# A table of PSUM banks for a ring of seven, and an inverse moved from VectorE to GpSimd

### Which function is being tuned?

```python
q = (x @ Wq + bq).reshape(b, s, h, dh)          # b=2, s=1024, h=16, dh=8
k = (x @ Wk + bk).reshape(b, s, h, dh)
v = (x @ Wv + bv).reshape(b, s, h, dh)
lam = exp((lq1 * lk1).sum(-1)) - exp((lq2 * lk2).sum(-1)) + 0.8
scores = einsum('bihd,bjhd->bhij', q, k) * dh ** -0.5 * lam[None, :, None, None]
attn = softmax(scores, axis=-1)
out = einsum('bhij,bjhd->bihd', attn, v)
mean, var = out.mean(axis=(1, 3), keepdims=True), out.var(axis=(1, 3), keepdims=True)
normed = (out - mean) * rsqrt(var + EPS) * gn_w + gn_b
y = normed.reshape(b, s, d) @ Wo + bo
x = layernorm(x + y)
```

### What was edited?

The ring is replaced by two written tables of banks (and one for the units that follow the outputs' turning). Both banks of every pair of maxima are now neighbours in rising order, so each pair is one reduction over 1024 columns. A user waits for the last user of each of its own banks. The banks of the tail, of unit 14's output, of its last shift, and of the group norm change too. The inverse of the sums leaves VectorE's list of extra steps and becomes an element-wise power with -1 on GpSimd, at the head of the `normalise` that uses it.

```diff
-OUT_BANK = [7] * 14 + [6, 7]
+OUT_BANK = [7] * 14 + [0, 7]
-RING_BANKS = (1, 0, 6, 5, 4, 3, 2)
-TAIL_BANK = (2, 0, 4)
+TAIL_BANK = (1, 3, 5)
+PLAIN = "01 26, 34 50, 12 34, 56 10, 2 34 56, 12 30, 45 16, 23 45".split(", ")
+TURNED = "01 26, 34 50, 12 34, 56 02, 1 34 56, 01 2 43, 56 0 14, 23 56".split(", ")
+AFTER_TURNED = "01 23, 45 60".split(", ") + PLAIN[2:]
+
+def bank_users():
+    users = []
+    for i in range(TAIL):
+        u, kt = divmod(i, TILES)
+        turned = u - 1 in TURNS[0:2]
+        row = (TURNED if turned else AFTER_TURNED if u == 0 or u - 2 in TURNS[0:2] else PLAIN)[kt].split()
+        if kt == SHIFT_AT:
+            users.append(("shift", u + 1, 0, int(row.pop(0))))
+        users += [("max", i + M_AHEAD, a, int(bank)) for a, bank in enumerate(row.pop(0))]
+        if turned and kt in (O_TURN_AT, O_TURN_AT + 1):
+            users.append(("turn", TURNS.index(u - 1), kt - O_TURN_AT, int(row.pop(0))))
+        users += [("s", i, a, int(bank)) for a, bank in enumerate(row[0])]
+    return users
...
-        HALF_BANK, GN_BANK = (3, 4), (5, 4)
+        HALF_BANK, GN_BANK = (5, 6), (3, 4)
...
+        def banks_free(pe, *users):
+            needed = {}
+            for user in users:
+                name, count = released(BEFORE[user], BANK_OF[user])
+                needed[name] = max(count, needed.get(name, 0))
+            for name, count in needed.items():
+                pe.wait_ge(z[name], count)
...
             def normalise(u):
                 n = TURNS.index(u)
+                g.wait_ge(z["vst"], 6)
+                g.wait_ge(z["o_read"], 2 * n + 2)
+                g.tensor_tensor(o_inv[:], o_split[:, :, DH:3 * (DH + 1):DH + 1], neg_one[:].unsqueeze(2).broadcast_to([P, 16, 3]), ALU.pow).then_inc(z["o_inv"], 1)
                 g.wait_ge(z["o_inv"], n + 1)
...
-            def invert(u):
-                n = TURNS.index(u)
-                v.wait_ge(z["o_read"], 2 * n + 2)
-                if n:
-                    v.wait_ge(z["o_all"], 3 * n)
-                v.reciprocal(o_inv[:], o_split[:, :, DH:3 * (DH + 1):DH + 1]).then_inc(z["o_inv"], 1)
...
-                if ring_bank("max", b, 0) > ring_bank("max", b, 1):
-                    v.tensor_reduce(to, m_slot(b), AX.X, ALU.max, negate=True).then_inc(z["m_read"], 1)
-                else:
-                    v.tensor_reduce(to[:, 1:2], ps[:, 0, :], AX.X, ALU.max, negate=True)
-                    v.tensor_reduce(to[:, 0:1], ps[:, 6, :], AX.X, ALU.max, negate=True).then_inc(z["m_read"], 1)
+                v.tensor_reduce(neg_parts[:].rearrange("p r t c a -> p (r t c) a")[:, at, :], m_slot(b), AX.X, ALU.max,
+                                negate=True).then_inc(z["m_read"], 1)
```

More of the change, by code:

```diff
@@ L48 @@
 SLOTS = 3
-RAW_AT, SHIFT_AT, O_TURN_AT, INVERT_AT = 2, 4, 5, 10
+RAW_AT, SHIFT_AT, O_TURN_AT = 2, 4, 5
 V_LAG = 3
@@ L66 @@
 O_TURN_2_AT, O_TURN_3_AT = STEPS - 11, STEPS - 3
-RING_BANKS = (1, 0, 6, 5, 4, 3, 2)
-TAIL_BANK = (2, 0, 4)
[L71 to L85, removed]
+TAIL_BANK = (1, 3, 5)
[15 more added lines that the diff above has]
+    return users
+USERS = bank_users()
+BANK_OF = {user[0:3]: user[3] for user in USERS}
+LAST_USER, BEFORE = {}, {}
+for _user in USERS:
+    BEFORE[_user[0:3]] = LAST_USER.get(_user[3])
+    LAST_USER[_user[3]] = _user[0:3]
 def shift_bank(u):
-    return 6 if u in (0, UNITS - 1) else ring_bank("shift", u)
+    return 6 if u == 0 else 0 if u == UNITS - 1 else BANK_OF["shift", u, 0]
 LOAD_FROM, LOADS, PREPARE_FROM, PREPARE = 1, 3, 5, 4
@@ L148, in differential_attention @@
         o_inv = sb("o_inv", [P, 16, 3])
+        neg_one = sb("neg_one", [P, 16])
         o_all = sb("o_all", [P, TILES, PAIRS, 2, DH])
@@ L190, in m_slot @@
         def m_slot(b):
[L191 to L201, removed]
+            at = SLOT_BANK[b % SLOTS] if b < HEAD else BANK_OF["max", b, 0]
+            return ps[:, at:at + 2, :]
         def m_free(pe, b):
             if b >= HEAD:
-                ring_free(pe, "max", b, 2)
+                banks_free(pe, ("max", b, 0), ("max", b, 1))
             elif b >= SLOTS and (b - SLOTS) % 2 == 0:
@@ L210, in m_free, with released, last_read @@
                 pe.wait_ge(z["m_helped"], b - SLOTS + 1)
[L212 to L217, removed]
+        def released(user, bank):
+            if user is None:
+                return (("m_helped", HEAD - 2), ("m_helped", HEAD), ("m_over", HEAD), ("shiftT_sb", 1))[bank // 2]
+            kind, n, part = user
             return {"max": ("m_read", n - HEAD + 1), "s": ("e_done", 2 * n + part + 1), "shift": ("shiftT_sb", n + 1),
                     "turn": ("o_read", 2 * n + part + 1)}[kind]
[L221 to L231, removed]
+        def banks_free(pe, *users):
[5 more added lines that the diff above has]
+                pe.wait_ge(z[name], count)
+        def last_read(pe, *banks):
+            for bank in banks:
+                name, count = released(LAST_USER[bank], bank)
+                pe.wait_ge(z[name], count)
         @block.sync
@@ L310, in _ @@
             g.memset(neg_half[:], -0.5).then_inc(z["vst"], 1)
+            g.memset(neg_one[:], -1.0).then_inc(z["vst"], 1)
             g.wait_ge(z["k_minus"], 1)
@@ L447, in o_copy @@
                 at = slice(256 * part, 256 * part + 256)
-                nc.scalar.copy(o_split[:].rearrange("p x c -> p (x c)")[:, at], ps[:, ring_bank("turn", n, part), at]).then_inc(z["o_read"], 1)
+                nc.scalar.copy(o_split[:].rearrange("p x c -> p (x c)")[:, at], ps[:, BANK_OF["turn", n, part], at]).then_inc(z["o_read"], 1)
             for n in range(HELPED):
@@ L471, in _ @@
                     for a in range(2):
-                        nc.scalar.activation(e_ring[:, i % E_RING, a, :], ps[:, ring_bank("s", i, a), :], ACT.Exp).then_inc(z["e_done"], 1)
+                        nc.scalar.activation(e_ring[:, i % E_RING, a, :], ps[:, BANK_OF["s", i, a], :], ACT.Exp).then_inc(z["e_done"], 1)
                 else:
@@ L555, in _ @@
                     extras.setdefault(TILES * (u + 1), []).append((maximum, u))
-                if u - 1 in TURNS[0:2]:
-                    extras.setdefault(TILES * u + INVERT_AT + M_AHEAD - 2, []).append((invert, u - 1))
             for n in range(HELPED):
@@ L571, in _ @@
                 at = b % (TILES * M_RING)
-                to = neg_parts[:].rearrange("p r t c a -> p (r t c) a")[:, at, :]
-                if ring_bank("max", b, 0) > ring_bank("max", b, 1):
-                    v.tensor_reduce(to, m_slot(b), AX.X, ALU.max, negate=True).then_inc(z["m_read"], 1)
-                else:
-                    v.tensor_reduce(to[:, 1:2], ps[:, 0, :], AX.X, ALU.max, negate=True)
-                    v.tensor_reduce(to[:, 0:1], ps[:, 6, :], AX.X, ALU.max, negate=True).then_inc(z["m_read"], 1)
+                v.tensor_reduce(neg_parts[:].rearrange("p r t c a -> p (r t c) a")[:, at, :], m_slot(b), AX.X, ALU.max,
+                                negate=True).then_inc(z["m_read"], 1)
                 for step, u in extras.get(b, ()):
@@ L730, in maxima @@
                     rows = slice(HALF_ARRAY * a, HALF_ARRAY * a + HEAD_ROWS)
-                    m = mm(m_bank(b, a), q_stack[rows, pair, q0:q0 + P], k_stack[rows, pair, 512 * c:512 * c + 512], start=True, stop=not less)
+                    m = mm(m_slot(b)[:, a, :], q_stack[rows, pair, q0:q0 + P], k_stack[rows, pair, 512 * c:512 * c + 512], start=True, stop=not less)
                 if less:
@@ L735, in maxima @@
                         rows = slice(HALF_ARRAY * a, HALF_ARRAY * a + HEAD_ROWS)
-                        m = mm(m_bank(b, a), q_stack[rows, pair, q0:q0 + P], k_minus[rows, :], start=False, stop=True)
+                        m = mm(m_slot(b)[:, a, :], q_stack[rows, pair, q0:q0 + P], k_minus[rows, :], start=False, stop=True)
                 m.then_inc(z["m_ready"], 1)
@@ L745, in scores @@
                 if i < TAIL:
-                    ring_free(pe, "s", i, 2)
+                    banks_free(pe, ("s", i, 0), ("s", i, 1))
                 elif i < TAIL + 3:
-                    for a in range(2):
-                        bank_free(pe, TAIL_BANK[i - TAIL] + a)
+                    last_read(pe, TAIL_BANK[i - TAIL], TAIL_BANK[i - TAIL] + 1)
                 else:
@@ L753, in scores @@
                     rows = slice(HALF_ARRAY * a, HALF_ARRAY * a + HEAD_ROWS + 2)
-                    bank = ring_bank("s", i, a) if i < TAIL else TAIL_BANK[(i - TAIL) % 3] + a
+                    bank = BANK_OF["s", i, a] if i < TAIL else TAIL_BANK[(i - TAIL) % 3] + a
                     m = mm(ps[:, bank, :], k_stack[rows, pair, kt * P:(kt + 1) * P], q_stack[rows, pair, 512 * qc:512 * qc + 512], start=True, stop=True)
@@ L783, in o_turn @@
                 if n < 2:
-                    ring_free(pe, "turn", n, 1, part)
-                bank = ring_bank("turn", n, part) if n < 2 else OUT_BANK[TURNS[n]]
+                    banks_free(pe, ("turn", n, part))
```

(7 more changed lines are left out.)

### Where does the old version spend its time?

How to read it: one execution, slowest core, us unless ns; L and a number is a source line. 1 busy time by engine, 2 the same in 40 slices (tenths; PEclk the granted TensorE clock), 3 DMA queues, 4 the chain that set the end, 5 groups by cost and what they waited for, 6 DMA issues and landing times.

```text
span 285.0 us, 6557 instructions; the slowest of 8 cores (282.4 to 285.0 us)
## 1 busy us (share of the span) xinstructions
PE 265.1 (93%) x2318; PEld 122.5 (43%) x2324; DVE 228.8 (80%) x483; ACT 210.1 (74%) x464; POOL 76.0 (27%) x128
## 2 busy tenths in 40 slices
PE   6999899999999999999999999988977999999992
PEld 2433232222222322222223233445454567899991
DVE  0658799999999999999998960358799845988762
ACT  2648599999999999999999999413588934866420
POOL 8140000000031253133312500025377621522100
PEclk9999999999999999999999999999999999999998
DMA  6464214333773000000000000005600000298200
GB/s 160 123 228 140 78 47 132 118 113 98 207 186 97 2 4 2 1 3 4 0 3 1 4 3 1 2 0 106 209 3 2 0 3 0 19 265 273 79 0 18
DMA packets 19947, 19.50 MB, mean 68 GB/s; under 512 B 2936, under 2 KB 16904, under 8 KB 19912
## 3 DMA queue, kind: packets, MB, share of 16 engines
q1 hardware_dynamic: 18796, 18.43, 22.9%
q10 hardware_dynamic: 1120, 0.66, 0.9%
HBM read 15.70 MB, written 3.31 MB: 67 GB/s over the span
## 4 chain that ended last, share of the span: by engine, by line
PE 37%; DVE 32%; issue 18%; POOL 4%; DMA 3%; ACT 3%; SPq 1%; DVEq 0%; POOLq 0%
DVE neg_parts L574 18%; PE ps L776 7%; PE ps L755 4%; PE ps L731 3%; PE ps_w L1341 3%; DVE neg_parts L577 2%; DVE neg_parts L578 2%; PE ps L690 2%; PE ps_w L1325 2%; PE ps L698 2%; DVE probs L1192 2%; DMA w_attn<-in_w_attn 2%; PE ps_e L1759 2%; PE ps_w L1355 1%; DMA q_stack<-qk_rows 1%
## 5 line engine op out<-in xcount | busy, mean ns | idle before, releaser
L472 ACT ACTIVATE e_ring<-ps 128x512 f32<-128x512 f32 x228 | 123.8, 595 | 9.7 <-PE ps L755 7.6
L574 DVE TENSOR_REDUCE neg_parts<-ps 128x2 f32<-128x1024 f32 x99 | 115.5, 1216 | 2.6 <-PE ps L731 2.2
L776 PE MATMUL ps<-e_ring,v_stage 128*32 128x256 f32 x1024 | 81.2, 391 | 0.9 <-ACT o_raw L440 0.8
L755 PE MATMUL ps<-q_stack,k_stack 50*128 50x512 bf16 x256 | 49.7, 386 | 0.2
L731 PE MATMUL ps<-k_stack,q_stack 48*128 48x512 bf16 x256 | 48.5, 379 | 1.4 <-DMA q_stack<-qk_rows 0.9
L776 PEld LDWEIGHTS ps<-e_ring,v_stage 128*32 128x32 f32 x1024 | 20.5, 108 | 43.8 <-ACT e_ring L472 29.8
L755 PEld LDWEIGHTS ps<-q_stack,k_stack 50*128 50x128 bf16 x256 | 12.3, 92 | 50.8 <-ACT e_ring L472 27.0
L328 POOL CAST shift<-neg_top 128x8 bf16<-128x8 f32 x15 | 2.9, 191 | 109.7 <-DVE neg_top L542 96.4
L1593 ACT ACTIVATE silu<-ps_e 128x256 f32<-128x256 f32 x32 | 12.3, 385 | 14.6 <-PE ps_e L1746 14.5
L1124 ACT ACTIVATE probs<-probs,bias 128x256 f32<-128x256 f32 x32 | 15.9, 499 | 3.7 <-DVE bias L1199 3.6
L690 PE MATMUL ps<-warm 128*128 128x512 bf16 x59 | 16.8, 414 | 1.6 <-DVE warm L490 1.2
(11 more groups left out here) (229 smaller groups left out, 401.8 us busy)
## 6 DMA issues: line engine op xcount, KB each, us to landing
w_raw<-in_L_ffn_W_up SPq DMA_DIRECT2D x6, 512.0 KB, 8.4
share_all<-share_rows SPq DMA_DIRECT2D x6, 512.0 KB, 5.4
w_down<-in_L_ffn_W_down SPq DMA_DIRECT2D x4, 512.0 KB, 5.6
qk_rows<-parts SPq DMA_DIRECT2D x4, 384.0 KB, 3.1
k_stack<-qk_rows SPq DMA_DIRECT2D x14, 96.0 KB
q_stack<-qk_rows SPq DMA_DIRECT2D x14, 96.0 KB
qk_rows<-parts SPq DMA_DIRECT2D x4, 256.0 KB, 3.4
parts<-in_L_ffn_W_up SPq DMA_DIRECT2D x4, 256.0 KB, 5.8
```

The lines of the kernel that those rows point to most:

```text
L472: nc.scalar.activation(e_ring[:, i % E_RING, a, :], ps[:, ring_bank("s", i, a), :], ACT.Exp).then_inc(z["e_done"], 1)
L574: v.tensor_reduce(to, m_slot(b), AX.X, ALU.max, negate=True).then_inc(z["m_read"], 1)
L755: m = mm(ps[:, bank, :], k_stack[rows, pair, kt * P:(kt + 1) * P], q_stack[rows, pair, 512 * qc:512 * qc + 512], start=True, stop=True)
L776: m = mm(ps[row:row + 32, bank, at:at + 256].rearrange("p (t q) -> p t q", t=2), v_stage[:, kt, 2 * V_ORDER.index(pair) + a, :], e, start= ...
```

### What were the times without the change?

| | |
|---|---|
| time, median of 3 runs | 288.41 us |
| profiled execution, its own time | 286.77 us |
| its span on the slowest core | 285.0 us |
| PE busy | 265.1 us (93%) |
| DVE busy | 228.8 us (80%) |
| ACT busy | 210.1 us (74%) |
| POOL busy | 76.0 us (27%) |
| row maxima in one piece, L574 | 99, mean 1216 ns |
| exponentials, L472 | 228, mean 595 ns |

### What happened to the run time?

Run time went up by 1.7%.

| | before | after |
|---|---|---|
| median time, 6 runs each | 288.17 us | 293.32 us |
| profiled execution, its own time | 286.77 us | 293.15 us |
| span, slowest core | 285.0 us | 291.3 us |
| span, median core of each die | 283.7 and 283.7 us | 288.0 and 288.0 us |

The ratio after to before is 1.0169, 95% interval 1.0127 to 1.0211. The forecast was 288.5 us, range 286.3 to 290.3.

What follows compares the result with a forecast made beforehand. The attention loop was taken to run through VectorE, near balance with TensorE and ScalarE. 288.4 us less 1.4 gained plus 1.8 for a late GpSimd shift gave 288.8; forecast 288.5 us, range 286.3 to 290.3.

Steps and rivals of the forecast that it cites:

- GpSimd would be late: First power, right behind a shift on GpSimd: some 6.7 us against 5.2 us to spare, next shift about 1.8 us late.
- the sum: Attention stage's effect on kernel time: 288.4 - 1.4 + 1.8 = 288.8 us; likeliest time set a little below, at 288.5 us.
- lateness costs only itself: Late GpSimd shift in the attention loop: about 1.8 us, all on the loop, with no further cost counted.
- a way to 292 us: GpSimd's power takes 10 us with its strided operand, holds next shift back 5 us; slower by over 1%, chance 0.08.
- the unsplit maxima gain 0.85 us: VectorE in the attention loop: fourteen maxima no longer split in two, 0.06 us each, about 0.85 us in all.
- the reciprocals are worth 0.6 us: Two reciprocals of 0.44 us leave VectorE, in loops that TensorE's turnings lengthen already; 0.6 us counted.
- the 1.4 us of gain: VectorE time taken out of the attention loop, from unsplit maxima and removed reciprocals: about 1.4 us gained.
- the second power does no harm: Second power on GpSimd: no GpSimd shift behind it, ends before the last units' outputs need it.

### Why was the prediction wrong?

**Main cause.** The kernel became slower, 293.32 against 288.17 us (ratio 1.0169, 1.0127 to 1.0211), because the inverse of 48 columns as a power takes 8.07 us in one GpSimd instruction, and stands in GpSimd's queue ahead of the next unit's shift. That shift was 2.9 us late, once. TensorE idled for 2.91 us, its granted clock fell to half, and the next unit took 10.7 to 13.6 us, by core, in place of 9.33. With the power alone, on the old ring of banks, the ratio was 1.0138 (1.0069 to 1.0206) with the same late turning and the same slow unit; with the table alone the profiled execution took 287.17 us and both were absent; with the power cut in three parts over three units the ratio was 1.0005 (0.996 to 1.0049).

**That GpSimd would be late: right, its size was short.** The prediction took 0.13 us a column from the difference between powers of one and two columns, so 6.7 us, and a shift 1.8 us late. Measured were 8.07 us and 2.9 us late. From 2 to 48 columns the cost is (8.07 - 0.70) / 46 = 0.16 us a column, and the 16 columns of the cut version (2.95 us) lie on that line. Two nearly equal durations were stretched over a factor of 24; an error of 0.03 us in their difference is 1.4 us at the end. That accounts for 1.1 us of the 4.5 us between the sum, 288.8 us, and the measured 293.3. GpSimd's other work ahead of that shift, multiplications and 2.5 us of preparing weights, was there before the change as well; putting the preparation behind the shift was not tried.

**That lateness costs only itself: wrong, and this is the step that failed.** The sum counted the late shift's microseconds and nothing after them. The clock was missing. After the wait the eight value matmuls took 1.08 us instead of 0.64, and the four microseconds from 116 to 120 of core 3 were granted 0.60 of full clock, those of core 7 0.50; on core 7 the unit behind the wait took 13.57 us, 4.24 more than its usual 9.33. Thirteen matmuls without use, put into the wait, left the turning as late as it was, kept the clock at 1.00 and brought that unit to 9.26 or 9.27 us on every core. That execution took 289.85 us against 293.15, and its median core's span was 1.1 us shorter (286.9 against 288.0 us). So the sum lacked a term of 1.3 us at the least, on the cores with a short slow unit, and of 4.2 us on core 7. The two levels seen are 2.4 GHz before the wait (granted clock 1.00) and 1.2 GHz after it (0.50). The Trainium skill, "TensorE: Matmul & The Clock Gate", section "What's actually happening", describes just these two rates, the lower one after idleness; by that rule the matmuls behind the wait take up to twice their time, and the trace agrees on the two levels and shows 1.7 times for the groups of eight (1.08 against 0.64 us). The time is that of the slowest of eight cores, and the slow unit differed by core: the median core's span grew by 4.3 us, the slowest's by 6.3 us. How much of the difference between the two is the clock's is not shown, since core 3, as slow as core 7 (291.3 us), had one of the short slow units (10.69 us) and reached the late turning 3 us after core 7. The prediction did name a way to 292 us, a power of 10 us and a shift 5 us late; the power was shorter and the shift less late than that, so that way did not come true.

**That the unsplit maxima gain 0.85 us: wrong with this table, the second step that failed.** They were to be worth 0.06 us each. The prediction saw that the maxima of step 5 (a unit has steps 0 to 7) would wait for ScalarE's copy of the shift and counted nothing for it, as VectorE would still have work. That was wrong. The table alone leaves plain units at 9.33 us, with a wait of 0.19 us at that step. What was gained (GpSimd's shift is waited for 0.34 in place of 0.42 us) is given back at step 5. Another table, in which step 5 does not share the shift's bank and step 7 needs only the first exponential of step 5, took the plain units to 9.27 us, 0.06 us a unit, the size foreseen; that this is the price of the split maxima, and of nothing else in which the ring and that table differ, was not tried by itself. Its two turned units gave 0.4 us back, and its ratio to the kernel before was 0.9992 (0.9957 to 1.0027). Merely moving the shift's bank to the scores made the units 9.44 us.

**That the reciprocals are worth 0.6 us: right on the ring, not in the change.** With them off VectorE and the ring kept, the two units that held them went from 10.24 to 9.95 us, 0.3 us each. The change keeps about 0.1 us of it in each, since the table itself lengthens them from 10.24 to 10.44 us and the units before them from 9.62 to 9.72; why was not tried. Of the 1.4 us of gain in the sum nothing arrived: on core 6 all units but the two slow ones together are 0.3 us longer than before, 1.7 us off the forecast. On that core the three missed terms are thus of one size: 1.7 us of gain that did not come, 1.1 us of lateness, 1.4 us of clock.

**That the second power does no harm: right in the main.** No shift of GpSimd's stands behind it. The last unit is 0.19 us longer than before (8.39 against 8.20 us). With the power alone it took 8.26 us and with the table alone 8.25 us, so the two together cost more there than the sum of both; why is open, and cutting the power in parts left it at 8.39.

### What carries over to other kernels?

Work moved to an engine with idle time has to fit the gap between two of its deadlines, as one instruction in a queue in which nothing overtook it: GpSimd was 73% idle, but what counted was the 5.2 us before the next shift. If it does not fit, cut it. When the critical engine is TensorE at full clock, price a stall as the stall plus what the clock takes afterwards, on the worst core. And when buffers are handed out by a table, a gain on one engine is lost if a buffer comes from the slowest reader of the moment: follow each new neighbour's release, not only the engine that was relieved.

### What was not expected of the hardware?

- A power on GpSimd grows by 0.16 us for each column of 128 partitions (0.70, 2.95 and 8.07 us for 2, 16 and 48 columns). An addition on GpSimd grows by about 2 ns a column: `q_rot` (256 columns) took 754 ns and `k_rot` (512) 1279 ns in the kernel before. The Trainium skill, "GPSIMD Engine Reference", section "3.1 Elementwise — side-by-side cycle accounting", has 4497 ns for an addition of 2048 columns, by estimate 2.2 ns a column, and the trace agrees for additions. On VectorE the reciprocal of the same 48 columns took 0.44 us, 18 times less.
- TensorE had been busy 9.00 of 9.00 us at a granted clock of 1.00 (core 3, 103 to 112 us); then it stood idle for 2.9 us once, the granted clock fell on all eight cores, and the slow unit cost 1.3 us at the least and 4.2 us at the most, with the same program.
- In a loop of three nearly equal engines a unit's length hardly shows which of them binds: the ring with split maxima and the table without them both came to 9.33 us. The table's 9.33 is ScalarE's copy of the shift, since the table without that wait took 9.27; that the ring's 9.33 is VectorE's split readings fits the numbers but was not isolated.
